# Attention on one core: value products of a unit in two groups of two key blocks instead of four groups of one

**Profile.** The page is one execution under the profiler, slowest core; times in us unless marked ns, Lnnn a source line. Parts: engine busy times, 40 slices in busy tenths (PEclk is TensorE's granted clock), DMA queues, the critical chain, the costliest instruction groups (busy, mean ns, idle before and its releaser), DMA issues. The chain is left out here.

```text
span 609.1 us, 12219 instructions
## 1 busy us (share of the span) xinstructions
PE 503.0 (83%) x3527; PEld 348.6 (57%) x3528; DVE 385.6 (63%) x1296; ACT 234.9 (39%) x480; POOL 317.7 (52%) x368
## 2 busy tenths in 40 slices
PE   2998999989989957886995589899979735979990
PEld 1444554645545426876995244644647634969990
DVE  3787978887898746762447539641684687533454
ACT  1233576757676833432443043101022222424440
POOL 1347158944256566375455664057150475685552
PEclk9998999999999978998999589899989956998996
DMA  7067113223322113443444000000000012332254
GB/s 197 13 186 241 45 48 107 80 75 115 110 68 65 46 43 100 117 122 104 118 125 148 23 0 0 1 1 1 0 1 0 19 43 71 86 93 75 70 155 117
DMA packets 46520, 46.11 MB, mean 76 GB/s; under 512 B 8661, under 2 KB 39952, under 8 KB 46320
## 3 DMA queue, kind: packets, MB, share of 16 engines
q1 hardware_dynamic: 36384, 30.70, 18.1%
q0 software_dynamic: 4544, 9.35, 4.5%
q10 hardware_dynamic: 5536, 5.38, 2.9%
HBM read 31.68 MB, written 15.12 MB: 77 GB/s over the span
## 5 line engine op out<-in xcount | busy, mean ns | idle before, releaser
L1265 ACT ACTIVATE store<-ps 128x512 f32<-128x512 f32 x160 | 90.3, 596 | 40.7 <-PE ps L817 40.4
L1037 DVE TENSOR_REDUCE at_mx<-ps 128x1 f32<-128x512 f32 (+1 forms) x128 | 72.9, 615 | 14.0 <-PE ps L804 13.5
L475 POOL DMA_INDIRECT expert_rows<-r_rows,r_sloti x64 | 62.9, 983 | 30.5 <-issue 16.3
L802 PE MATMUL ps<-at_hats 72*128 72x512 bf16 (+3 forms) x256 | 68.6, 306 | 5.0 <-DVE at_mx L1037 3.2
L1351 POOL TENSOR_SCALAR_AFFINE_SELECT store<-store 128x512 f32<-128x512 f32 x64 | 38.8, 633 | 45.9 <-ACT store L1265 45.8
L817 PE MATMUL ps<-at_hats 74*128 74x512 bf16 (+3 forms) x256 | 60.3, 299 | 1.5 <-DMA at_hats<-at_mT 1.1
L611 POOL DMA_INDIRECT expert_results<-at_vall x39 | 39.1, 1003 | 36.6 <-DVE at_vall L553 23.2
L611 POOL DMA_INDIRECT expert_results<-store x39 | 39.1, 1001 | 31.8 <-DVE store L553 20.9
L834 PE MATMUL ps<-store,at_vext 128*32 128x128 f32 (+3 forms) x512 | 48.4, 455 | 5.6 <-POOL store L1351 5.6
L804 PE MATMUL ps<-c_mask_q_bf,c_ident_bf 128*128 128x128 bf16 x256 | 50.4, 222 | 0.0
L585 PE MATMUL ps<-at_vall,at_hats 128*128 128x128 f32 x312 | 43.3, 284 | 4.1 <-issue 2.0
(11 more groups left out here) (310 smaller groups left out, 1033.8 us busy)
## 6 DMA issues: line engine op xcount, KB each, us to landing
at_hats<-parts SPq DMA_DIRECT2D x48, 96.0 KB
at_hats<-parts SPq DMA_DIRECT2D x16, 288.0 KB
moe_w<-moe_w_dram SPq DMA_DIRECT2D x8, 512.0 KB, 4.5
store<-ssm_tables_dram SPq DMA_DIRECT2D x35, 86.0 KB
at_vall<-expert_rows SPq DMA_DIRECT2D x39, 64.5 KB
store<-expert_rows SPq DMA_DIRECT2D x39, 64.5 KB
at_hats<-expert_results SPq DMA_DIRECT2D x8, 256.0 KB, 3.9
sm_gates<-expert_results SPq DMA_DIRECT2D x8, 256.0 KB, 3.4
```

Of the source, the lines that this page charges most:

```text
L475: pool.indirect_dma_start(self.xs_dram[:, :], bass.IndirectOffsetOnAxis(self.sloti[:, n, k:k + 1], 0), self.rows[:, k, n, :], None).then_i ...
L802: pe.matmul(bankA(n)[:, col:col + (t + 1) * P], hatq[0:MROW, slot, h, t * P:(t + 1) * P], hatk[0:MROW, slot, h, 0:(t + 1) * P], start=True ...
L1037: m = dve.tensor_reduce(mx[:, u % 2, t, h:h + 1], bankA(n)[:, 0:(t + 1) * P], AX.X, ALU.max)
L1265: act.activation(pt[:, u % 2, j // 2, S * (j % 2):S * (j % 2 + 1)], bankB(n), ACT.Exp).then_inc(s_e, 1)
```

**Timings so far.**

| what | value |
|---|---|
| median of 3 runs | 612.53 us (606.94, 612.53, 612.54) |
| profiled execution | 610.8 us, span 609.1 us |
| busy over the span: TensorE, VectorE, ScalarE, GpSimd | 503.0, 385.6, 234.9, 317.7 us |
| stretch of 94 to 114 us: TensorE, VectorE, ScalarE busy of 20 | 19.66, 17.20, 13.86 us |
| stretch of 174 to 194 us: the same | 19.46, 16.52, 13.73 us |
| granted TensorE clock in both stretches | 1.00 |
| value products (L834), first and last start | 75.8 and 227.8 us |

**Computes.**

```python
scores = jnp.einsum('bhqd,bhkd->bhqk', q, k) / jnp.sqrt(D)      # 16 heads of 8
scores = jnp.where(causal[None, None], scores, -jnp.inf)
weights = jax.nn.softmax(scores, axis=-1)
out = jnp.einsum('bhqk,bhkd->bhqd', weights, v)                 # the value products
out = out.transpose(0, 2, 1, 3).reshape(B, S, E)
return out @ Wo.T + bo
```

**Modification.** The value products of unit u - 1 stand after b chunks 4 and 8, two key blocks each time; before, one key block stood after each of b chunks 2, 4, 6 and 8. Nothing else is changed, and the order of the products within a group of four heads stays.

```diff
                     if j < NB_:
                         b_chunk(u, j)
-                    if u and j in (2, 4, 6, 8):
+                    if u and j in (4, 8):
+                        pv(u - 1, k - 2)
                         pv(u - 1, k - 1)
                     if j == 4 and u + 1 < UNITS:
                         bank_m_read(used)
```

**Forecast.** The prediction took TensorE to set the pace of the attention units. Over 13 units, minus 4 to 5 us for switches and plus 4 to 6 us for stalls came to about zero: 612.5 us, range 607 to 617.

**Outcome.** Slower: a run takes 1.1% more time than it did.

The changed kernel took 615.23 us (median of 10 runs, 612.79 to 621.97) against 609.72 us for the kernel before (10 runs, 606.45 to 612.54): a ratio of 1.0108, 95% interval 1.007 to 1.0147. It is slower by 1.1%. The profiled execution took 616.1 us, span 614.4 us. The ratios and their intervals leave out executions over 1.5% above the fastest of their kernel, among them one of 1,714.89 us of the kernel with the first pair at chunk 4 alone.

The account below looks back on a forecast made before the run.

Parts of the forecast that it names:

- TensorE sets the pace before: Sixteen attention units, 76 to 219 us: TensorE busy nearly throughout in undisturbed stretches, with few waits for VectorE's maxima.
- A switch costs 0.24 us at most, and 0.05 to 0.1 us of it stays at the seam: Between score and 32-column value products: 0.09 us in, 0.15 us column-independent; two switches fewer give back 0.3 to 0.4 us a unit.
- VectorE is 0.3 to 0.5 us behind when chunk 3 wants its bank: Without value products at chunk 2, maxima (0.62 to 0.69 us) lag TensorE's 0.48 us chunks; the stall eats about all the gain.
- Switches and stalls sum to about zero over 13 units: Attention loop: minus 4 to 5 us for switches, plus 4 to 6 us for stalls, so 612.5 us.
- The slower case: Units 5 to 13: VectorE's router and tail work, no longer hidden, adds 0.5 us to each stall: about 619 us.
- A gain in the last units is lost in the wait for GpSimd: Units 14 and 15 follow ScalarE, without score chunks for maxima; a gain in the last vanishes in the GpSimd wait behind it.

**Why the prediction was wrong: it summed one kind of wait and left out another.**

The main cause of the 1.1% loss: the value products that left chunks 2 and 6 had covered waits of TensorE, and those waits came to more than the saved switches give back. In the profiled executions, over 13 units, the saved switches are worth 5.8 us. TensorE's added waits for VectorE's maxima, ahead of chunks 3 and 4, come to 6.2 us, 0.82 us ahead of chunk 3 in a quiet unit. Its added waits ahead of the tail's and the router's products come to another 5.7 us. With 0.1 us of rest that makes 6.2 us lost. (A chunk is what TensorE makes for one bank of scores; the chunks whose maxima VectorE takes share three banks, so chunk 3 waits for the maximum of chunk 0. A quiet unit is one without tail or router work.)

The runs show both halves. A kernel that kept all four groups and only moved the first from chunk 2 to chunk 3 was slower by 1.48% (0.89 to 2.07%), with 6.2 us of added waits for maxima in 13 units and no others. Moving only the first two key blocks together to chunk 4 gave a ratio of 1.011 (1.000 to 1.022); moving only the last two to chunk 8 gave 1.000 (0.996 to 1.004), one switch gained in each unit and about as much lost at chunk 7. With VectorE's long maxima cut to 128 columns the changed kernel and the one before took the same, 606.8 and 606.7 us. No run took the tail's and the router's work out of the loop; their 5.7 us are read from the traces.

- *TensorE sets the pace before.* Right. With over 2 us less VectorE work in a unit the kernel before gained at most about 4 us in all.
- *A switch costs 0.24 us at most, and 0.05 to 0.1 us of it stays at the seam.* The price was right and the seam free: two key blocks that took 1.00 and 0.67 us apart, plus 0.09 us to get into each, take 1.52 to 1.53 us together with one entry of 0.09 us. A switch is worth the full 0.24 us, two of them 0.47 us a unit, where the prediction had 0.3 to 0.4. (The Trainium skill, "TensorEngine Tiling (Array Packing)", section "Key Properties", says that a change of tiling mode drains TensorE, a change of tile not; the 0.24 us between modes and the free seam within one agree.)
- *VectorE is 0.3 to 0.5 us behind when chunk 3 wants its bank.* Right place, wrong size for a quiet unit: the wait stands exactly there, but it is 0.82 us, and another 0.09 us ahead of chunk 4. From the start of chunk 9's maximum VectorE needs 1.38 us for two maxima, 0.67 us until it begins the next, 0.60 us for that and 0.14 us until TensorE starts, 2.79 us; TensorE wanted the bank after 1.97 us (99.70 to 101.67 us). In the stretch of 160 to 181 us that the prediction's rows come from, the two negations take 0.34 us in place of 0.67 (173.58 to 173.92 us), and no masking by GpSimd runs beside the second; with 0.34 us the same chain gives 0.49 us. That this is how the count went wrong is a reading, as the prediction doesn't give its terms. So a quiet unit has +0.82 +0.09 -0.47 = +0.44 us, and the trace has 9.10 against 8.66.
- *Switches and stalls sum to about zero over 13 units.* This is the step that failed. The two terms it names did about cancel, -5.8 and +6.2 us where it had -4 to -5 and +4 to +6, but by luck in part: 0.82 us holds for the quiet units alone, and with what the kernel before already waited the mean ahead of chunk 3 was 0.44 us. All other waits stood in the sum at nothing, and they were +5.7 us. The units came to +6.2 us together, and the medians lie 5.5 us apart.
- *The slower case: router and tail work in units 5 to 13, hidden behind the value products at chunks 2 and 6, adds 0.5 us to each unit's stall.* This is close to what happened. The added wait was not VectorE's for maxima but that of the tail's and router's own products: three second rounds of the tail at chunk 3 wait for VectorE to read the first (0.69 us each), six times products at chunk 7 wait for ScalarE's copy of the maxima rows (0.43 to 0.48 us), and the tail's products in unit 14 wait 0.78 us for ScalarE. Unit 9, the first with both kinds, lost 1.04 us. (Nine units at 0.5 us make 4.5 us, so 617 us and not the 619 that was given.)
- *A gain in the last units is lost in the wait for GpSimd.* That wait shrank from 5.6 to 4.3 us, so it took up 1.3 us of the delay rather than a gain; the rest came through to the end undiminished.

The measured 615.23 us lies inside the range of 607 to 617, and that is luck: the range stood around 612.53 us, the median of three runs of the kernel before, which over ten runs is 609.72. Chance had 0.14 for slower by over 1%. The rows would have given more: the waits that had no price, of small operations and of everything else that the moved products covered, all have the same sign.

**What to carry to other kernels.**

In a loop that interleaves products for several engines, work that needs no bank of its own is also padding, and its place decides more than its count: put it where the engine that empties the banks is furthest behind, here just after a unit's last maxima and the short dependent operations behind them. A change that saves switches by moving such work must be checked chunk by chunk: against the number of banks, and for every other product behind the old place, which may wait for a reader too. An engine that is busy 83% on average can still be the one waited for in nearly every unit. To count its lag, read the small operations at more than one place of the loop and look at what the other engines do then: here the same pair took 0.34 or 0.67 us. And take stalls of TensorE from start to start: 0.65 us drawn as idle were 0.82 us lost.

**What the runs showed of the hardware that wasn't expected.**

VectorE's second negation, an operation with two inputs on 128x16, took 0.17 us alone and 0.51 to 0.55 us when GpSimd's masking ran as it started, and then ended 0.02 to 0.03 us after the masking. The first negation, with one input, took 0.17 us at the same place (101.11 us, within the masking of 100.58 to 101.80 us). In the quiet units this is 0.34 us of the 0.82 us that TensorE waits. That the one waits for the other is read from the ends and was not tested.

The way out of a group of value products (128x32 tiles) cost TensorE 0.15 us before a score product and 0.03 us before the transposes of the maxima rows (128x8 tiles).

TensorE's granted clock falls to half (1.2 GHz) for some us within this busy loop, at other places in each profile. Stretches of the changed kernel (TensorE, its weight loads, VectorE, ScalarE and GpSimd busy, then granted clock, DMA share and GB/s):

```profile
176.00:178.00 2.00, 1.65 (x12) 0.64 (x15) 1.97 (x7) 1.37 (x3) 0.17 (x1) 0.98 0.00 0
178.00:180.00 2.00, 2.00 (x16) 0.57 (x9) 1.86 (x8) 0.37 (x1) 1.81 (x3) 0.50 0.03 8
180.00:182.00 2.00, 2.00 (x19) 0.96 (x11) 0.68 (x2) 0.20 (x1) 2.00 (x4) 0.67 0.00 0
```

There the pair of value products took 3.02 us in place of 1.71. It fell after TensorE had waited 0.92, 0.58 and 0.35 us for maxima within 4 us. The kernel before had such a spell at 56 to 60 us (clock 0.62 and 0.53), which the changed kernel's profile hasn't, and so the two profiles are about even in this. With the pairs at chunks 2 and 6 one lasted 20 us, and began after waits of 1.25 and 0.58 us for maxima:

```profile
165.00:170.00 5.00, 3.70 (x43) 2.40 (x35) 4.68 (x15) 3.48 (x8) 2.39 (x4) 1.00 0.37 107
170.00:175.00 5.00, 4.46 (x20) 1.00 (x21) 3.25 (x10) 1.19 (x3) 1.94 (x3) 0.51 0.01 3
...
185.00:190.00 5.00, 5.00 (x25) 2.11 (x27) 2.87 (x7) 1.79 (x3) 3.90 (x6) 0.50 0.08 26
```

It stayed low with TensorE drawn as busy from 175 to 190 us. That some waits of the same length in the kernel before (0.80 and 0.58 us at 171 to 174 us) brought no fall stays unexplained, and it wasn't tried. A spell of 3.4 us is worth 1.5 to 2 us by the units that hold it, the long one 9 us. Whether such spells make up the half per cent by which runs of one kernel differ here wasn't tested.
